# Setup moved off ScalarE and ahead, FFN weight splits in pieces of three experts, in an adaLN block on one Trainium2 chip

## The chip, the cores and the metric

The kernel runs on the 8 cores of one Trainium2 chip. Each core takes one sequence of the batch of eight and computes it alone; no core waits for another. The time is the device time of the slowest core, in microseconds (us). The instructions run on TensorE (PE; its weight loads are PEld), VectorE (DVE), ScalarE (ACT), GpSimd (POOL) and SyncE (SP, which here only starts DMAs).

## The reference

For each sequence x (512 tokens, 128 features), with a condition vector c:

```
mod = silu(c) @ wmod -> sa, ca, ga, sb, cb, gb           (128 each)
g*  = (2*(g* >= 0) - 1) * max(|g*|, 0.25)                for ga and gb
h   = layernorm(x) * (1 + ca) + sa
q   = gelu(rope(h @ wqr + bqr));  k = gelu(rope(h @ wkr + bkr))
v   = gelu(h @ wkv + bkv) @ wv + bv                      16 heads of 8
o   = causal softmax(q k^T / sqrt(8)) v
x   = x + ga * (o @ wo + bo)
h   = layernorm(x) * (1 + cb) + sb
s   = sigmoid(h @ gate_w^T);  the 8 best of 16 experts by s + bias,
      weights s / sum(s of the 8) * 2.826
y   = sum over experts of weight * (silu(h wg_e) * (h wu_e)) wd_e
      + the shared expert, always taken
x   = x + gb * y
```

## The kernel before, in words

Everything stays on chip. The 512 tokens are two halves of 256. The 16 heads are four quads of four; a quad's four heads sit on four lanes of 32 partitions. The program of each engine is a list of steps, and semaphores (`wait_ge`, `then_inc`) order steps of different engines. An engine runs its list strictly in order, so a step that waits holds up all that stands behind it.

Setup, the same on every run and written out by hand: the first layer norm on VectorE (`norm_stats`, three Newton steps for 1/sqrt, `normed`, which writes `xn` at L584), its transpose (L803) and `hT` (L598); four projections (L808) whose results `rotate` (L615) multiplies with the rope tables; Gelu on ScalarE into `qk` and `qk_hi`, and `qk_lo` as the difference (`low_part`, L621). Beside it GpSimd clears and fills tables: `sel` (L279, six casts of the identity), `ckv`, `mcol`, `k_stack`. Two of the modulation vectors per token feature (`mods` 2 and 3) and the two gates come from matmuls at L813 and L815; ScalarE copies them out of PSUM (L403 to L406) and `signed_gates` on VectorE makes the signed, clamped gates. GpSimd folds them into `wo` and `bo` (L296 to L300) and into the down weights (`gated_weights`, L314).

The FFN weights are used as a high and a low part: ScalarE writes the high part (`high_weights`, L457), GpSimd the difference (`low_weights`, L308). The 17 experts (the shared one first) are split in pieces of `PIECE` experts, gate and up weights apart.

From the first queries on, the order of all engines comes from a planner, `work_orders`: it knows each step's engine, an assumed length and what it needs, and picks at each moment the ready step with the longest way to the end, corrected by the table `FAVOUR`. The steps are: `queries`/`keys` (stack q and k of a quad with the selection matrices, L821/L822; ScalarE drains q, ScalarE and VectorE drain k for half 0, and `flat` drains the keys of the other half, which a DMA lays out), `row` (scores, L881, with the mask, L883; VectorE takes the row maxima, L664), `split` (GpSimd splits the maxima of a quad, L328/L330), `turn` (PE adds them to q, L892/L894, ScalarE copies out, L444), `cols` (transposed scores, L911), `exp` (L465), `mask` (GpSimd clears above the diagonal, L337), `attend` (L928), then an epilogue per half (`xs`, `back`, `norm`, `oT`, `wo`, `x1`, Newton, `normed`, `h2T`), `routes` with `scores`, `highest`, `combine` on VectorE, and 17 experts per half: `gate_up` (L990 to L992), `tanh` (L490), `gated` (L732), `hidden` (L741), `down` (L1002), `weigh` (L505), `sum` (L350). `warm` steps (L1028) and `keep_warm` are matmuls on zeros whose result is not used; they fill gaps that the planner sees. The scores of a `cols` group share four PSUM banks, so a group cannot start before the `exp` steps of the last group are done. Three more banks, later seven, go round among rows, turns and the FFN's products.

At the end VectorE adds the last expert to the sum (L780) once GpSimd has added the one before it.

## Time and profile before

| | us |
|---|---|
| median of three runs | 115.53 (115.44 to 115.79) |
| the profiled execution | 115.75 |
| its span on the slowest core (core 6) | 114.0 |
| its eight spans | 112.9 to 114.0 |
| PE busy | 106.2 (93%) |
| DVE busy | 83.6 (73%) |
| ACT busy | 79.4 (70%) |
| POOL busy | 67.6 (59%) |

The span runs from a core's first instruction to its last; 1.75 us of the execution lie around it. A busy PE is one with a matmul between its start and its modelled end, so the zero matmuls count as busy too. The granted clock is 1.0 over the whole span of core 6, the higher of TensorE's two levels. The waits of PE that the profile lists are short (none over 1.3 us, and 1.3 us in two waits at the first transposes is the largest sum); the long waits are those of ACT and POOL for PE's results.

### The profile page before, as it was taken

The numbers are of one execution on the slowest core, as the hardware profiler recorded it, in microseconds if no ns is written. First come the engines' busy times: TensorE is split into PE (matmuls) and PEld (weight loads), VectorE is DVE, ScalarE is ACT, GpSimd is POOL, SyncE is SP. The second block draws the span as 40 slices with busy tenths as digits, with TensorE's granted clock in tenths as the row PEclk, the third lists the DMA queues.
The fourth block names the chain that finished last, engine by engine and source line by source line (L and its number), as shares of the span: only waits on it lengthen the run. The fifth ranks groups of instructions, "written<-read, shape, count | busy, mean of one in ns | idle before, by whom it ended". The sixth has DMA issues, their size and how long they took to land.

```text
span 114.0 us, 2571 instructions; the slowest of 8 cores (112.9 to 114.0 us)
## 1 busy us (share of the span) xinstructions
PE 106.2 (93%) x871; PEld 77.6 (68%) x871; DVE 83.6 (73%) x224; ACT 79.4 (70%) x181; POOL 67.6 (59%) x108
## 2 busy tenths in 40 slices
PE   6995999899899999999999999999999999999960
PEld 2342435465576556666556878989999998999940
DVE  5488588599987797978995543968787698775842
ACT  5980049899999056772879796399658857888850
POOL 7535088662799979965041424068677736768570
PEclk9999999999999999999999999999999999999999
DMA  1999407960070000000000000000000001000001
GB/s 18 243 260 307 177 0 238 266 278 9 12 172 3 3 6 0 0 0 0 6 0 0 6 0 0 6 0 0 0 3 0 6 3 46 0 0 6 0 0 46
DMA packets 2632, 6.03 MB, mean 53 GB/s; under 512 B 411, under 2 KB 1852, under 8 KB 2236
## 3 DMA queue, kind: packets, MB, share of 16 engines
q1 hardware_dynamic: 2476, 5.75, 17.1%
q8 instruction: 7, 0.11, 0.4%
q10 hardware_dynamic: 144, 0.13, 0.4%
q14 instruction: 5, 0.04, 0.1%
HBM read 5.09 MB, written 0.26 MB: 47 GB/s over the span
## 4 chain that ended last, share of the span: by engine, by line
PE 73%; DVE 13%; ACT 4%; DMA 3%; issue 3%; POOLq 1%; POOL 1%; DVEq 0%; ACTq 0%
PE banks L1002 11%; PE banks L881 11%; PE banks L928 9%; PE banks L990 6%; PE banks L991 6%; PE banks L992 6%; PE banks L911 4%; DMA xt<-in_x 3%; PE banks L808 3%; PE banks L883 3%; PE banks L892 2%; DVE mx L664 2%; DVE hid L741 1%; DVE k_stack L641 1%; DVE xn L584 1%
## 5 line engine op out<-in xcount | busy, mean ns | idle before, releaser
L350 POOL TENSOR_TENSOR xt<-xt,qk 128x256 f32<-128x256 f32 x33 | 24.2, 734 | 16.4 <-ACT qk L505 10.7
L664 DVE TENSOR_REDUCE mx<-banks 128x1 f32<-128x512 f32 (+3 forms) x44 | 25.9, 636 | 4.1 <-PE banks L883 3.9
L465 ACT ACTIVATE probs<-banks 128x768 f32<-128x768 f32 (+1 forms) x24 | 19.9, 886 | 9.0 <-PE banks L911 8.7
L1002 PE MATMUL banks<-wd_raw,hid 128*128 128x128 f32 x136 | 20.9, 283 | 0.6 <-DVE hid L741 0.4
L505 ACT ACTIVATE qk<-banks,comb 128x128 f32<-128x128 f32 x62 | 18.7, 367 | 1.9 <-PE banks L1002 0.7
L732 DVE SCALAR_TENSOR_TENSOR qk<-qk,banks 128x256 f32<-128x256 f32 x34 | 14.1, 417 | 7.9 <-ACT qk L490 7.7
L1002 PEld LDWEIGHTS banks<-wd_raw,hid 128*128 128x128 f32 x136 | 17.6, 190 | 2.5 <-DVE hid L741 1.6
L490 ACT ACTIVATE qk<-banks 128x256 f32<-128x256 f32 x34 | 13.0, 387 | 8.5 <-PE banks L992 5.2
L881 PE MATMUL banks<-k_stack,q_stack 128*128 128x512 f32 (+1 forms) x44 | 18.0, 464 | 0.2 <-DVE mx L664 0.2
L741 DVE TENSOR_TENSOR hid<-qk,banks 128x256 f32<-128x256 f32 x34 | 14.1, 419 | 4.9 <-PE banks L1002 2.7
L337 POOL TENSOR_SCALAR_AFFINE_SELECT probs<-probs 128x512 f32<-128x512 f32 x16 | 9.8, 634 | 9.2 <-ACT probs L465 9.1
L990 PE MATMUL banks<-qk_hi,wg_hi 128*128 128x256 f32 x34 | 11.6, 342 | 0.0
L883 PE MATMUL banks<-mask_sb,identb 128*128 128x128 bf16 (+2 forms) x44 | 11.2, 254 | 0.0
L928 PE MATMUL banks<-probs,vpad 128*32 128x256 f32 (+1 forms) x192 | 11.1, 350 | 0.0
L790 PE MATMUL banks<-zeros 128*128 128x512 bf16 x31 | 9.7, 464 | 1.1 <-DVE zeros L542 1.1
L881 PEld LDWEIGHTS banks<-k_stack,q_stack 128*128 128x128 f32 x44 | 8.5, 193 | 2.5 <-DVE mx L664 1.5
L990 PE MATMUL banks<-qk_hi,wu_hi 128*128 128x256 f32 x34 | 9.5, 280 | 0.0
L992 PE MATMUL banks<-qk_hi,wu_hi 128*128 128x256 f32 x34 | 9.5, 280 | 0.0
L991 PE MATMUL banks<-qk_hi,wu_lo 128*128 128x256 f32 x34 | 9.5, 280 | 0.0
L992 PE MATMUL banks<-qk_hi,wg_hi 128*128 128x256 f32 x34 | 9.5, 279 | 0.0
L991 PE MATMUL banks<-qk_hi,wg_lo 128*128 128x256 f32 x34 | 9.5, 279 | 0.0
L883 PEld LDWEIGHTS banks<-mask_sb,identb 128*128 128x128 bf16 x44 | 4.2, 96 | 6.0 <-issue 3.0
(134 smaller groups left out, 206.6 us busy)
## 6 DMA issues: line engine op xcount, KB each, us to landing
wd_raw<-in_wd SPq DMA_DIRECT2D x1, 1088.0 KB, 10.2
wg_raw<-in_wg SPq DMA_DIRECT2D x1, 1088.0 KB, 7.6
wu_raw<-in_wu SPq DMA_DIRECT2D x1, 1088.0 KB, 9.9
trig_sb<-in_trig SPq DMA_DIRECT2D x1, 512.0 KB, 7.2
k_stack<-trig_sb SPq DMA_DIRECT2D x4, 128.0 KB, 2.4
proj_sb<-in_proj SPq DMA_DIRECT2D x1, 339.0 KB, 6.2
xt<-in_x SPq DMA_DIRECT2D x1, 256.0 KB, 4.0
mod_sb<-in_mod SPq DMA_DIRECT2D x1, 256.0 KB, 7.7
```

The lines of the kernel that those rows point to most:

```text
L350: pool.tensor_tensor(y, y, ye[:, n % 2, :], ALU.add).then_inc(pool_sum, 1)
L465: act.activation(probs[h][:, g % 2, pair, b * 2 * HT:b * 2 * HT + wide], banks[:, COL_BANK + 2 * i:COL_BANK + 2 * i + 2, 0:wide], ACT.Exp, ...
L505: ins = act.activation(ye[:, n % 2, cols], b_y(n)[:, cols], ACT.Copy, scale=comb[:, HN * h + t, e - 1:e])
L664: v.tensor_reduce(dst, tile_.rearrange("p (a c) -> p a c", a=dst.shape[1]), AX.X, ALU.max).then_inc(dve_rows, 1)
L741: v.tensor_tensor(hid[:, n % 2, :], th[:, n % 2, :], b_gu(n)[:, HT:2 * HT], ALU.mult).then_inc(dve_hid, 1)
L881: mm(dst, q_stack[:, g, m * P:cols], k_stack[:, g, heads[0]:heads[-1] + 1, 0:cols], start=True, stop=False, skip_group_check=True)
L883: mm(dst[:, :, m * P:cols], identb[:, :], mask_sb[:, :].rearrange("p (a c) -> p a c", a=1).broadcast_to([P, len(heads), P]), start=False, ...
L928: last = mm(b_attn[LANE * c:LANE * (c + 1), HT * gp + q0:HT * (gp + 1)], vpad[:, j, LANES * g + c, :], probs[h][:, g % 2, c, P_AT[h][j]:P_ ...
L990: mm(dst, hi[:, e, :], h2_hi[:, cols], start=(m == 0), stop=False, skip_group_check=True)
L991: mm(dst, lo[:, e, :], h2_hi[:, cols], start=False, stop=False, skip_group_check=True)
L992: last = mm(dst, hi[:, e, :], h2_lo[:, cols], start=False, stop=True, skip_group_check=True)
L1002: last = mm(b_y(n)[:, P * t:P * (t + 1)], hid[:, n % 2, P * t:P * (t + 1)], wd_gb[:, n % NF, :], start=True, stop=True)
```

## The change

1. Setup. GpSimd clears `ckv` and `mcol` before it fills `sel`, and fills `sel` only when the first layer norm is done (`dve_ln1`). ScalarE no longer copies the modulation vectors and gates; `signed_gates` on VectorE reads them from PSUM, and gives seven instructions instead of four. Four zero matmuls ahead of the first queries are gone. The second `low_part`, `signed_gates` and the folding of the gates (`folded`) are steps of the planner.
2. `PIECE` is 3 instead of 6: twelve high and twelve low parts and six gated pieces instead of six, six and three.
3. In the planner the low parts wait for the last split of maxima of half 0, and its table `FAVOUR` and some assumed lengths are new, which gives another order on every engine.
4. The sum before the last is made on VectorE instead of GpSimd.

```diff
-PIECE = 6
+PIECE = 3
...
@@ gpsimd
             pool.memset(k_stack[:, 1, :, :].bitcast(F32), 0.0).then_inc(pool_keys, 1)
+            pool.memset(ckv[:, :], 1.0).then_inc(pool_ones, 1)
+            pool.memset(mcol[:, :, :].bitcast(F32), 0.0).then_inc(pool_zero, 1)
             pool.wait_ge(pool_zero, 1)
             pool.wait_ge(proj_loaded, 16)
+            pool.wait_ge(dve_ln1, LN1_STEPS)
             ...
                     pool.tensor_copy(dst, src).then_inc(pool_sel, 1)
-            pool.memset(ckv[:, :], 1.0).then_inc(pool_ones, 1)
-            pool.memset(mcol[:, :, :].bitcast(F32), 0.0).then_inc(pool_zero, 1)
...
@@ scalar
-            act.wait_ge(pe_mods, 2)
-            act.activation(mods[:, 2:3], b_mod2[:, 0:1], ACT.Copy).then_inc(act_gates, 1)
-            act.activation(mods[:, 3:4], b_mod2[:, 1:2], ACT.Copy, bias=1.0).then_inc(act_gates, 1)
-            act.activation(gates[:, :, :], b_gates, ACT.Copy).then_inc(act_gates, 1)
-            act.activation(size[:, :, :], b_gates, ACT.Abs).then_inc(act_gates, 1)
...
@@ vector, signed_gates
-                dve.wait_ge(act_gates, 4)
-                v.tensor_scalar(sign[:, :, :], gates[:, :, :], 0.0, 2.0, ALU.is_ge, ALU.mult).then_inc(dve_gates, 1)
-                v.tensor_scalar(size[:, :, :], size[:, :, :], 0.25, None, ALU.max).then_inc(dve_gates, 1)
+                dve.wait_ge(pe_mods, 2)
+                v.tensor_copy(mods[:, 2:3], b_mod2[:, 0:1]).then_inc(dve_mods, 1)
+                v.tensor_scalar(mods[:, 3:4], b_mod2[:, 1:2], 1.0, None, ALU.add).then_inc(dve_mods, 1)
+                v.tensor_scalar(sign[:, :, :], b_gates, 0.0, 0.5, ALU.is_ge, ALU.subtract).then_inc(dve_gates, 1)
+                dve.wait_ge(dve_gates, 1)
+                v.tensor_tensor(size[:, :, :], sign[:, :, :], b_gates, ALU.mult).then_inc(dve_gates, 1)
                 dve.wait_ge(dve_gates, 2)
-                v.scalar_tensor_tensor(out=gates[:, :, :], in0=sign[:, :, :], scalar=-1.0, in1=size[:, :, :],
-                                       op0=ALU.add, op1=ALU.mult).then_inc(dve_gates, 1)
+                v.scalar_tensor_tensor(out=gates[:, :, :], in0=size[:, :, :], scalar=0.125, in1=sign[:, :, :],
+                                       op0=ALU.max, op1=ALU.mult).then_inc(dve_gates, 1)
                 dve.wait_ge(dve_gates, 3)
-                v.tensor_scalar(gates[:, 1, :], gates[:, 1, :], 0.5, None, ALU.mult).then_inc(dve_gates, 1)
+                v.tensor_scalar(gates[:, 0, :], gates[:, 0, :], 4.0, None, ALU.mult).then_inc(dve_gates, 1)
+                v.tensor_scalar(gates[:, 1, :], gates[:, 1, :], 2.0, None, ALU.mult).then_inc(dve_gates, 1)
...
@@ vector, end
-            dve.wait_ge(pool_sum, n)
+            dve.wait_ge(pool_sum, n - 1)
+            dve.wait_ge(act_ye, n)
+            y = y_sum[:, HN:NT, :].rearrange("p n e -> p (n e)")
+            v.tensor_tensor(y, y, ye[:, (n - 1) % 2, :], ALU.add).then_inc(dve_sum, 1)
+            dve.wait_ge(dve_sum, 1)
...
@@ tensor
             last.then_inc(pe_mods, 1)
-            keep_warm(4)
...
 FAVOUR = {
-    "flat": 23750, "gated_weights": 750, "high_weights": -9500, ...
+    "flat": 4500, "gated_weights": 8000, "latents": -20000, ...
...
@@ work_orders
-        split.append(add("act", 730, ("high_weights", j), landed[j % 2]))
-        split.append(add("pool", 1760, ("low_weights", j), split[-1]))
+        split.append(add("act", 400, ("high_weights", j), landed[j % 2]))
+        split.append(add("pool", 900, ("low_weights", j), split[-1], ("pool", ("split", 0, 3))))
```

What this does to the order, at three places. First ScalarE, from the last Gelu of the setup to the first keys, before (`q_stack` are the queries' copies, `ckv` the latents, `k_stack` the keys, `trig_sb` the flat keys):

```order
L400 ACTIVATE qk_hi<-probs 128x512
L403 ACTIVATE mods<-banks 128x1
L404 ACTIVATE mods<-banks 128x1
L405 ACTIVATE gates<-banks 128x256
L406 ACTIVATE mod_sb<-banks 128x256
L415 ACTIVATE q_stack<-banks 128x512 x2
L411 ACTIVATE ckv<-banks,proj_sb 32x512
L415 ACTIVATE q_stack<-banks 128x512 x2
L426 ACTIVATE k_stack<-banks,proj_sb 32x256 x4
L433 ACTIVATE trig_sb<-banks,proj_sb 128x256 x2
L519 ACT_TABLE_LOAD
```

and now:

```order
L403 ACTIVATE qk_hi<-probs 128x512
L408 ACTIVATE ckv<-banks,proj_sb 32x512
L412 ACTIVATE q_stack<-banks 128x512 x2
L423 ACTIVATE k_stack<-banks,proj_sb 32x256 x4
L430 ACTIVATE trig_sb<-banks,proj_sb 128x256 x2
L517 ACT_TABLE_LOAD
L517 ACTIVATE idle<-cs_cols 128x1
L412 ACTIVATE q_stack<-banks 128x512
L454 ACTIVATE wg_hi<-wg_raw 128x384
L412 ACTIVATE q_stack<-banks 128x512
```

The four gate copies are gone, the latents come first, and two quads' keys stand ahead of the third quad's queries.

Second VectorE, from the second low part to the keys of the third quad, before (`mod_sb` holds the gates' signs and sizes, `vpad` the values, `mx` the maxima):

```order
L621 TENSOR_TENSOR qk_lo<-qk,qk_hi 128x512 x2
L603 TENSOR_SCALAR mod_sb<-gates 128x256
L604 TENSOR_SCALAR mod_sb<-mod_sb 128x256
L606 SCALAR_TENSOR_TENSOR gates<-mod_sb 128x256
L610 TENSOR_SCALAR gates<-gates 128x128
L641 TENSOR_SCALAR k_stack<-banks,proj_sb 32x256 x4
L650 COPY vpad<-banks 128x8x4x8 x2
L664 TENSOR_REDUCE mx<-banks 128x4
L641 TENSOR_SCALAR k_stack<-banks,proj_sb 32x256 x2
L664 TENSOR_REDUCE mx<-banks 128x2 x2
L641 TENSOR_SCALAR k_stack<-banks,proj_sb 32x256 x2
```

and now, from the signs on (the two copies of `mods` stand ahead of them):

```order
L603 TENSOR_SCALAR mod_sb<-banks 128x256
L605 TENSOR_TENSOR mod_sb<-mod_sb,banks 128x256
L608 SCALAR_TENSOR_TENSOR gates<-mod_sb 128x256
L612 TENSOR_SCALAR gates<-gates 128x128
L613 TENSOR_SCALAR gates<-gates 128x128
L642 TENSOR_SCALAR k_stack<-banks,proj_sb 32x256 x4
L651 COPY vpad<-banks 128x8x4x8 x2
L665 TENSOR_REDUCE mx<-banks 128x4
L665 TENSOR_REDUCE mx<-banks 128x2 x2
L665 TENSOR_REDUCE mx<-banks 128x4
L665 TENSOR_REDUCE mx<-banks 128x2 x2
L642 TENSOR_SCALAR k_stack<-banks,proj_sb 32x256 x4
```

All six maxima of the first two quads stand ahead of the keys of the last two.

Third GpSimd, from the folded gates to the masks, before (`wd_raw` are the down weights, `mcol` the split maxima, `wg_lo` and `wu_lo` the low parts, `probs` the masks):

```order
L314 TENSOR_TENSOR wd_raw<-wd_raw,gates 128x768
L328 CAST mcol<-mx 128x8
L330 TENSOR_TENSOR mcol<-mx,mcol 128x8
L308 TENSOR_TENSOR wg_lo<-wg_raw,wg_hi 128x768
L328 CAST mcol<-mx 128x8
L330 TENSOR_TENSOR mcol<-mx,mcol 128x8
L308 TENSOR_TENSOR wu_lo<-wu_raw,wu_hi 128x768
L328 CAST mcol<-mx 128x8
L330 TENSOR_TENSOR mcol<-mx,mcol 128x8
L308 TENSOR_TENSOR wg_lo<-wg_raw,wg_hi 128x768
L328 CAST mcol<-mx 128x8
L330 TENSOR_TENSOR mcol<-mx,mcol 128x8
```

and now, from the second pair of gated pieces on:

```order
L315 TENSOR_TENSOR wd_raw<-wd_raw,gates 128x384 x2
L329 CAST mcol<-mx 128x8
L331 TENSOR_TENSOR mcol<-mx,mcol 128x8
L315 TENSOR_TENSOR wd_raw<-wd_raw,gates 128x384
L315 TENSOR_TENSOR wd_raw<-wd_raw,gates 128x256
L329 CAST mcol<-mx 128x8
L331 TENSOR_TENSOR mcol<-mx,mcol 128x8
L338 AFFINE_SELECT probs<-probs 128x4x128 x2
L329 CAST mcol<-mx 128x8
L331 TENSOR_TENSOR mcol<-mx,mcol 128x8
L309 TENSOR_TENSOR wg_lo<-wg_raw,wg_hi 128x384
L338 AFFINE_SELECT probs<-probs 128x4x128 x2
```

No low part stands among the four splits of half 0 any more; gated pieces stand there in their place, and the low parts follow between the masks.

## Rows read from the trace of the kernel before

**Rows 1.** Spans of two cores (microseconds; clock is the mean granted TensorE clock).
```profile
core 4: 112.9 us, clock 0.993
...
core 6: 114.0 us, clock 1.000
```

**Rows 2.** Timeline of core 4, then of core 6 (start, length, engine, line, operands, count, [idle before]).
```profile
9.81 0.81 DVE L598 TENSOR_SCALAR hT<-banks,mods 128x512 f32<-128x512 f32 x1 [0.50 <-PE banks L803]
...
10.92 0.81 DVE L598 TENSOR_SCALAR hT<-banks,mods 128x512 f32<-128x512 f32 x1 [0.50 <-PE banks L803]
```

**Rows 3.** Timeline of core 6, first layer norm and what GpSimd does beside it.
```profile
4.82 0.87 DVE L561 BATCH_NORM_STATS2 stats<-xt 128x6 f32<-128x128 f32 x4 [1.67 <-DMA xt<-in_x]
...
7.62 1.48 POOL L279 CAST sel<-proj_sb 128x128 fp32r<-128x128 f32 x6 [3.27 <-DMA proj_sb<-in_proj]
...
8.46 1.96 DVE L584 TENSOR_SCALAR xn<-xt,mv,rstd 128x128 f32<-128x128 f32 x4
...
9.04 0.52 POOL L281 MEMSET ckv<- 33x512 f32 x1
...
9.50 0.52 POOL L282 MEMSET mcol<- 128x512 f32 x1
```

**Rows 4.** Timeline of core 3, the same scaling of x.
```profile
8.41 1.10 DVE L584 TENSOR_SCALAR xn<-xt,mv,rstd 128x128 f32<-128x128 f32 x4
```

**Rows 5.** Timeline of core 1, the core on which x arrives last.
```profile
5.25 0.87 DVE L561 BATCH_NORM_STATS2 stats<-xt 128x6 f32<-128x128 f32 x4 [2.12 <-DMA xt<-in_x]
...
9.09 1.10 DVE L584 TENSOR_SCALAR xn<-xt,mv,rstd 128x128 f32<-128x128 f32 x4
```

**Rows 6.** Chain that ended last, four pieces (start, length, what).
```profile
17.55 0.86 PE banks L790 x4
...
18.41 0.23 PE banks L821
...
34.60 0.45 PE banks L911 x7
...
62.77 0.18 PE banks L990
```

**Rows 7.** Timeline of core 6, from the second low part to the first exponentials.
```profile
18.29 0.69 DVE L621 TENSOR_TENSOR qk_lo<-qk,qk_hi 128x512 fp32r<-128x512 f32 x1 [0.40 <-ACT qk_hi L400]
...
18.91 1.09 ACT L415 ACTIVATE q_stack<-banks 128x512 fp32r<-128x512 f32 x2
...
21.84 2.05 DVE L641 TENSOR_SCALAR k_stack<-banks,proj_sb 32x256 fp32r<-32x256 f32 x4 [1.23 <-PE banks L822]
...
26.35 1.29 DVE L664 TENSOR_REDUCE mx<-banks 128x2 f32<-128x512 f32 x2
...
32.97 1.53 ACT L465 ACTIVATE probs<-banks 128x768 f32<-128x768 f32 x2
```

**Rows 8.** Groups by form (busy, mean ns): weight splits, a two-input VectorE sum from SBUF.
```profile
L308 POOL TENSOR_TENSOR wg_lo<-wg_raw,wg_hi 128x768 fp32r<-128x768 f32 x2 | 3.6, 1816 | 0.0
...
L308 POOL TENSOR_TENSOR wg_lo<-wg_raw,wg_hi 128x640 fp32r<-128x640 f32 x1 | 1.6, 1557 | 0.0
...
L457 ACT ACTIVATE wg_hi<-wg_raw 128x768 fp32r<-128x768 f32 x2 | 1.7, 848 | 0.0
...
L457 ACT ACTIVATE wg_hi<-wg_raw 128x640 fp32r<-128x640 f32 x1 | 0.7, 743 | 0.0
...
L692 DVE TENSOR_TENSOR qk_hi<-hT,qk_hi 128x256 fp32r<-128x256 f32 x2 | 0.9, 426 | 1.2 <-ACT qk_hi L477 1.2
```

**Rows 9.** Busy time by stretch (us, then PE, PEld, DVE, ACT, POOL, each with its count).
```profile
31.60:62.60 31.00, 30.87 (x334) 19.68 (x334) 25.48 (x59) 20.86 (x33) 20.69 (x31) 1.00 0.07 16
...
87.00:95.00 8.00, 7.79 (x65) 7.21 (x63) 6.30 (x25) 5.91 (x19) 4.84 (x8) 1.00 0.01 3
```

**Rows 10.** Timeline of core 6, the end.
```profile
109.60 1.59 POOL L350 TENSOR_TENSOR xt<-xt,qk 128x256 f32<-128x256 f32 x2 [0.42 <-ACT qk L505]
...
111.22 0.61 DVE L780 SCALAR_TENSOR_TENSOR xn<-banks,comb,xt 128x128 f32<-128x128 f32 x2 [1.41 <-POOL xt L350]
```

More of the change, by code:

```diff
@@ L369, in _ @@
             for step in orders["pool"]:
-                if step[0] == "split":
+                if step[0] == "fold":
+                    folded()
+                elif step[0] == "split":
                     split_max(*step[1:])
@@ L743, in _ @@
             for step in orders["dve"]:
-                if step[0] == "row":
+                if step[0] == "low":
+                    low_part(step[1])
+                elif step[0] == "gates":
+                    signed_gates()
+                elif step[0] == "row":
                     row_max(*step[1:])
@@ L1009, in values @@
                 pe.wait_ge(wv_loaded, 16)
[L1010 removed]
+                pe.wait_ge(dve_mods, 4)
+                pe.wait_ge(dve_gates, 2)
                 for n in range(NT):
@@ L1070 @@
 FAVOUR = {
-    "flat": 23750, "gated_weights": 750, "high_weights": -9500, "keys": 29750, "latents": 6500, "low_weights": -30750,
-    "queries": 179000, "sum": 62250, "values": 18000, "weigh": -16000, ("attend", 0): -1000, ("attend", 1): -28750,
-    ("col", 0): 20750, ("col", 1): -16000, ("cols", 0): -79750, ("cols", 1): -41000, ("epilogue", 0): 5750,
-    ("epilogue", 1): 103250, ("exp", 0): -3750, ("exp", 1): -2000, ("experts", 0): 40000, ("experts", 1): 5750,
-    ("mask", 0): -14000, ("mask", 1): 19000, ("route", 0): -2500, ("route", 1): -65000, ("row", 0): -3250, ("row", 1): 250,
-    ("split", 0): 750, ("turn", 0): 4250, ("turn", 1): 12750, ("xs", 0): -1250,
+    "flat": 4500, "gated_weights": 8000, "latents": -20000, "low_weights": 4000, "queries": 9500, "sum": -3500,
+    "values": -3250, "weigh": 65500, ("attend", 1): 2000, ("col", 0): -46250, ("col", 1): -3750, ("cols", 0): 7250,
+    ("cols", 1): 27500, ("epilogue", 0): 107750, ("epilogue", 1): 107250, ("exp", 0): 22000, ("exp", 1): 20750,
+    ("experts", 0): -1750, ("experts", 1): 45250, ("mask", 0): 500, ("mask", 1): 16750, ("route", 0): -40250,
+    ("route", 1): -6500, ("row", 0): -24250, ("row", 1): -17000, ("split", 0): 14750, ("turn", 0): -21500,
+    ("turn", 1): 44250, ("xs", 0): 8750,
 }
@@ L1124, in work_orders @@
     laid = {}
+    low = add("dve", 700, ("low", 1))
+    signed = add("dve", 1750, ("gates",))
+    folded = add("pool", 2200, ("fold",), signed)
     for g in range(QUADS):
@@ L1127, in work_orders @@
         act_q = add("act", 480, ("queries", g), pe_q)
-        pe_k = add("pe", 430, ("keys", g), pe_q)
+        pe_k = add("pe", 430, ("keys", g), pe_q, low)
         act_k = add("act", 720, ("keys", g), pe_k, act_q)
@@ L1132, in work_orders @@
     flat = add("sp", 5000, ("keys",), act_k)
-    ckv = add("act", 660, ("latents",), ("act", ("queries", 0)))
-    pe_v = add("pe", 872, ("values",), ("pe", ("keys", 0)), ckv)
+    ckv = add("act", 660, ("latents",))
+    pe_v = add("pe", 872, ("values",), ("pe", ("keys", 0)), ckv, signed)
     dve_v = add("dve", 660, ("values",), pe_v)
@@ L1155, in first_epilogue @@
         at = add("act", 270, ("oT", h), at)
-        at = add("pe", 430, ("wo", h), at)
+        at = add("pe", 430, ("wo", h), at, folded)
         joined[h] = add("dve", 1540, ("x1", h), at)
```

32 lines of the change are left out of this document (16 added, 16 removed).

## The prediction

> **What bounds the kernel now.** I read the spans of the cores first, then the chain that ended last, then the timeline at its joints. Two cores compared give the main finding: core 4 starts `hT` at 9.81 and has a span of 112.9 us, core 6 starts it at 10.92 and has 114.0 [rows 1, 2]. The difference in the span (1.1) is the difference in the start of `hT` (1.11). All that follows is one rigid piece of 103.1 us, and what comes ahead of `hT` counts in full, on the core where it is latest.
>
> Within the rigid piece the chain is PE's. From 31.6 to 62.6 us PE shows 30.87 of 31.00 us busy, while DVE has 25.5, ACT 20.9 and POOL 20.7 [rows 9]. Gaps there are small, and some are filled with zero matmuls, so the row tells only that there is little left to remove behind the first `cols` groups; what can be gained is to have PE's work start earlier or with fewer fillers, and that only if the feeding engines keep up.
>
> **Ahead of hT.** On core 6 the four scalings of x (L584) take 1.96 us, beside the end of the casts and the memsets of `ckv` and `mcol`; on core 3, where those were further on, the same four take 1.10 us, and on core 1 1.10 [rows 3 to 5]. So 0.86 us of core 6 is contention. The change takes all three kinds of GpSimd instruction out of that stretch: the memsets follow the first two on GpSimd at once, while VectorE has its statistics, and the casts wait for the layer norm. The Newton steps, too, lose some 0.1 us of delay. Core 6 would start `hT` at 10.92 - 0.86 - 0.1 = 9.96. But the slowest core counts. Core 1, whose x arrives last (first statistics at 5.25 against 4.82), already has the fast scaling; only its Newton steps were slowed, and I take 0.3 us off its start of the scaling, 9.09, as from the statistics to the scaling it needs 3.84 us and core 6 needs 3.64, of which 0.1 is delay [rows 3, 5]. Its `hT` then starts at 8.79 + 1.10 + 0.5 = 10.39; the 0.5 is core 6's, from the end of the last scaling at 10.42 to 10.92 [rows 2, 3]. The slowest `hT` moves from 10.92 to 10.39: **-0.53 us** (bounds 0, if the contention only changes its place, and -0.96, if no core has a late x).
>
> The casts now run beside `hT` (L598, read from PSUM). No row has that pair. If they blocked it as the memsets blocked the scalings it would cost up to 0.86; if not, nothing. The rotation (PSUM input too) is not in question, the casts' 1.48 us [rows 3] being over by then. I take 0. The Trainium skill (SBUF — State Buffer, "Who interferes with whom") says that a VectorE instruction with at most one SBUF input outside the two-port modes does not contend with GpSimd, and that the shared pair is otherwise held for a whole instruction. By that rule hT stays clear and the scalings are freed; the 1.96 against 1.10 us agrees with its second half, and by the rule the term is the same -0.53.
>
> **From the queries to the first cols groups.** The four zero matmuls hold PE until 18.41 (0.86 us, from 17.55 [rows 6]); without them PE can begin the queries up to 0.5 us earlier. But ScalarE copies the queries from 18.91 on [rows 7], behind its four gate copies, and in the new order the latents stand in their place; I leave the start of the copies at 18.9, so the queries by themselves gain nothing. What gains is the order behind. VectorE makes seven gate instructions from 19.0, the end of its second low part [rows 7], to about 20.9: two tiny ones of about 0.15, three of 0.42 each as L692's 426 ns for 256 columns [rows 8], two of 0.2, small gaps. The first keys on VectorE then start at 20.9 against 21.84 [rows 7], 0.94 earlier. Then it has, before its last key of half 0, eight key instructions (four in 2.05, so 4.1), the values (0.8) and six maxima (0.65 each, from two in 1.29) [rows 7]: 20.9 + 8.8 = 29.7. ScalarE copies the last flat keys until 30.4, does three high pieces and starts the first exponential.
>
> A high piece of 768 columns takes 848 ns, of 640 743 ns, so 128 columns 105 ns and a fixed 218 ns; a piece of 384 takes 0.53 us by that, and 0.43 from start to start, as successive pieces overlap by about 0.1 [rows 8]. So ScalarE starts the first exponentials at 30.4 + 1.3 = 31.7, against 32.97 [rows 7]: 1.27 us earlier, and the second `cols` group, which needs their banks, moves from 34.60 [rows 6] to about 33.3. This is a gain of 1.3 us on PE, with the same set of steps behind it.
>
> **Where it is given back.** After that point the new order is tighter on the feeders. Walking it with the durations of the rows, PE waits about 0.5 us for the banks of the third `cols` group (two exponentials of 0.76 us [rows 7] behind two high pieces and a turn), 0.25 for the fourth, and about 0.1 at some turns: 0.85. The piece size adds work: six more high pieces at 0.22 of fixed time are 1.3 us of ScalarE; a low piece of 768 takes 1816 ns, of 640 1557 ns, so 259 ns per 128 columns and 262 fixed, a piece of 384 1.04 us, and nine more pieces of this kind on GpSimd (six low, three gated) are 2.4 us [rows 8]. ScalarE has 10 us and GpSimd 10 us free in 31 [rows 9], which hides it on average, not at each joint. I keep **-0.6 us** of the 1.3 (bounds -1.5, if PE is never kept waiting, and +1.2, if the joints wait twice what I walked and the low parts behind split (1,0) add to it).
>
> The Trainium skill (VectorE: DVE Perf Modes, "The TRN2 errata — SBUF-src ops pay a fixed extra latency per instruction") states 224 cycles of 1.2 GHz for such a ScalarE instruction, 0.19 us, near the row's 0.22. By the page the six pieces would cost 1.1 us of ScalarE, by the row 1.3.
>
> **FFN.** Its matmuls are the same. From 87.00 to 95.00, where the second half's routing sits on VectorE, PE shows 7.79 of 8.00 [rows 9], and the new order has the same queue of steps with one `down` less ahead of the last `back` step. **-0.1** (bounds ±0.6).
>
> **The tail.** GpSimd adds the last two sums in 1.59 us, 109.60 to 111.19, the first ending at 110.33, and VectorE's last add starts at 111.22 [rows 10]. Now VectorE adds the second sum itself, 0.43 us [rows 8] from about 110.40, then its last add at 110.87. **-0.35** (bounds -0.2 and -0.5).
>
> **The sum.** 0.53 + 0.6 + 0.1 + 0.35 = 1.58, say 1.6: the profiled execution of 115.75 (span 114.0 and 1.75 around it) becomes 114.15. It lay 0.2 above the median of the runs, 115.53, which becomes **113.9**.
>
> **The rivals.**
> - *PE keeps the whole lead.* If no joint waits, the lead of 1.3 and the 0.2 of fewer fillers and switches stay: 0.53 + 1.5 + 0.1 + 0.35 = 2.5, 113.0. For it speaks the slack of the feeders [rows 9]; against it, that the exponentials and PE alternate on the same four banks.
> - *The lead is lost in half 0's groups and only the ends count.* 0.53 + 0.35 = 0.9, 114.6. ScalarE's high pieces stand in twos and threes between exponentials; one extra wait of a piece per group is enough.
> - *Slower, by the queue of low parts.* Behind split (1,0) stand six low pieces, 6.2 us at 1.04, then split (1,1), then three more, 3.1 us, then the masks of group (1,0). Before, one piece of 1.56 stood there. I have split (1,0) at about 43 and the maxima of quad (1,1) at 48.4, so the split comes at 49.3, with PE's next turn wanted at 49.6. It decides when GpSimd is over 0.3 us later than that: each us from there on is one on PE, and again at the masks. With 2.5 us of lateness, from two-input contention on the low parts, the gain of 1.6 turns into a loss: 116.4.
> - *The setup change does nothing on the slowest core* (casts slow hT as much as the scalings are freed): 0.6 + 0.1 + 0.35 = 1.05, 114.5.
>
> **Chances.** Forecast 0.42, whole lead 0.20, only the ends 0.14, setup without effect 0.11, slower 0.13. The likeliest case's own range is 113.4 to 114.4. The range for 8 in 10 goes to the whole lead's lower side and leaves most of the slow case out: 112.6 to 115.5. A measurement of this kernel tells about 0.3% from no change, 0.35 us. Faster by more: all of the first four cases but 0.04, which fall short, so 0.83; within: those 0.04 and 0.02 of the slow case, 0.06; slower: the other 0.11.
>
> **What would show it.** Right: four scalings in 1.1 us on every core and `hT` at 10.4 or earlier on the latest; `hT` itself still 0.81; VectorE's first keys 9 to 10 us after hT's start, not 10.9; the second `cols` group 22.9 us after hT's start where it was 23.7; last add 0.35 us nearer to PE's end. Wrong: PE idle or zero matmuls at turn (1,1) or at the masks of (1,0), `hT` over 1 us, a first `gate_up` later than 51.85 us after hT's start (now 62.77 - 10.92 [rows 2, 6]). The forecast fails upward if the low parts on GpSimd take over 1.2 us a piece, downward if PE shows no wait from 33 to 45 us.

## The result: 0.7% slower

| | before | after |
|---|---|---|
| median of 15 runs each, us | 115.79 (115.44 to 117.6) | 116.67 (115.94 to 118.13) |
| ratio after to before | | 1.0073, 95% interval 1.0051 to 1.0095 |
| profiled execution, us | 115.75 | 116.55 |
| its span, slowest core | 114.0, core 6 | 114.8, core 7 |
| from the start of `hT` to the span's end, a core at full clock | 103.1 | 104.1 |

In some runs of either kernel a core has a lower granted clock and the run is longer; the medians take in all runs, the ratios leave out the slowest of these.

The forecast was 113.9 with a range to 115.5: the sign was wrong and the range missed. The chance that I had put on slower was 0.11.

The changed kernel's profile: the spans of two cores and their mean granted clock.

```profile
core 1: 113.4 us, clock 0.999
...
core 7: 114.8 us, clock 0.993
```

Its timeline, `hT` on core 1, then the scalings of x and `hT` on core 7 (start, length, engine, line, operands, count, [idle before]):

```profile
9.28 0.81 DVE L596 TENSOR_SCALAR hT<-banks,mods 128x512 f32<-128x512 f32 x1 [0.50 <-PE banks L812]
...
9.07 1.10 DVE L582 TENSOR_SCALAR xn<-xt,mv,rstd 128x128 f32<-128x128 f32 x4
10.67 0.81 DVE L596 TENSOR_SCALAR hT<-banks,mods 128x512 f32<-128x512 f32 x1 [0.50 <-PE banks L812]
```

Every core shows the four scalings in 1.10 or 1.11 us (1.96 on core 6 before [rows 3]) and `hT` in 0.81. Core 1 starts `hT` at 9.28, core 7 at 10.67, as its x came late (first statistics at 5.55, against 4.82 to 5.25 in [rows 3, 5]). 113.4 - 9.28 and 114.8 - 10.67 are both 104.1: the piece behind `hT` is rigid again, but 1.0 us longer than in [rows 1, 2].

The next rows are core 7's, from the gates to the second `cols` group, with the last pair of exponentials ahead of it.

```profile
20.54 2.04 DVE L642 TENSOR_SCALAR k_stack<-banks,proj_sb 32x256 fp32r<-32x256 f32 x4
...
31.19 1.52 ACT L462 ACTIVATE probs<-banks 128x768 f32<-128x768 f32 x2
...
32.81 0.45 PE L919 MATMUL banks<-qm_stack,k_stack 32*128 32x256 f32 x8
...
63.53 0.36 PE L998 MATMUL banks<-qk_hi,wg_hi 128*128 128x256 f32 x1
```

The first keys on VectorE start 9.87 us after `hT` (10.92 before), the second `cols` group 32.81 - 10.67 = 22.14 (23.68 before [rows 2, 6]). The lead of 1.54 us was there, and more of it than forecast. But the first expert's `gate_up` starts 63.53 - 10.67 = 52.86 after `hT`. The kernel before, core 6, in the same view:

```profile
62.61 0.34 PE L990 MATMUL banks<-qk_hi,wg_hi 128*128 128x256 f32 x1
```

62.61 - 10.92 = 51.69 (the 62.77 of [rows 6] is the chain's, another view), so it comes 1.17 later. Where does it go? From the second `cols` group to the first `gate_up` both kernels do the same matmuls on PE, the changed one with one zero matmul more. Busy time of this stretch (us, then PE, PEld, DVE, ACT, POOL), before on core 6, then the change on core 7:

```profile
34.60:62.61 28.01, 28.01 (x311) 17.65 (x311) 22.82 (x55) 17.87 (x28) 17.77 (x28) 1.00 0.01 2
```

```profile
32.81:63.53 30.72, 29.41 (x312) 17.73 (x312) 24.13 (x55) 20.07 (x35) 20.18 (x34) 1.00 0.05 11
```

The same work takes 2.71 us longer. 1.31 of that is idle time of PE, which had none before. The other 1.40 is busy time: a matmul that starts late, but before the modelled end of the one ahead, leaves no gap. Where these 1.40 arise isn't shown.

PE's waits from 43 to 63 us (engine, line, for what: total, times, longest):

```profile
PE banks L889 <- DVE mx L665: 0.9, 1, 0.9
PE banks L966 <- ACT oT L467: 0.3, 1, 0.3
```

So 0.9 of the 1.31 us are one wait for VectorE's row maxima, 0.3 one for ScalarE's copy of `oT` in the early epilogue. What VectorE and GpSimd had done up to that wait:

```profile
48.50 0.42 DVE L685 TENSOR_TENSOR xt<-xn,banks 128x256 f32<-128x256 f32 x1 [0.35 <-PE banks L966]
48.96 0.49 DVE L559 BATCH_NORM_STATS2 stats<-xt 128x6 f32<-128x128 f32 x2
...
49.76 0.17 DVE L564 TENSOR_SCALAR root<-mv 128x2 f32<-128x2 f32 x1
49.96 0.61 DVE L566 TENSOR_SCALAR rstd<-root 128x2 int32<-128x2 int32 x1
50.49 0.68 DVE L665 TENSOR_REDUCE mx<-banks 128x1 f32<-128x512 f32 x1
51.09 0.56 DVE L573 TENSOR_TENSOR root<-rstd 128x2 f32<-128x2 f32 x1
51.68 0.55 DVE L575 SCALAR_TENSOR_TENSOR root<-root 128x2 f32<-128x2 f32 x1
...
52.34 2.68 DVE L665 TENSOR_REDUCE mx<-banks 128x1 f32<-128x512 f32 x5
54.93 0.15 DVE L573 TENSOR_TENSOR root<-rstd 128x2 f32<-128x2 f32 x1
...
49.82 0.73 POOL L309 TENSOR_TENSOR wu_lo<-wu_raw,wu_hi 128x256 fp32r<-128x256 f32 x1
51.00 1.22 POOL L338 TENSOR_SCALAR_AFFINE_SELECT probs<-probs 128x512 f32<-128x512 f32 x2 [0.45 <-ACT probs L462]
```

`x1` of half 0 is added at 48.50 (before: 5 us later, at 53.48), and with it the statistics and the first Newton step stand ahead of the rows that PE needs. Three of their small operations take 0.55 to 0.61 us, where one takes 0.15 at 54.93. The first and the last end as a GpSimd instruction ends: 49.96 + 0.61 = 50.57, low part 49.82 + 0.73 = 50.55; 51.68 + 0.55 = 52.23, masks 51.00 + 1.22 = 52.22. The one between ends at 51.65, about where the first of the two masks does (51.00 + 0.63).

The tail, last sum on GpSimd, the added one on VectorE, last add (in [rows 10]: 110.33, the end of the first of the two sums, to 111.22, 0.89 us; now 111.49 to 111.99, 0.50):

```profile
110.77 0.72 POOL L351 TENSOR_TENSOR xt<-xt,qk 128x256 f32<-128x256 f32 x1 [0.42 <-ACT qk L503]
...
111.53 0.42 DVE L784 TENSOR_TENSOR xt<-xt,qk 128x256 f32<-128x256 f32 x1 [0.54 <-POOL xt L351]
111.99 0.61 DVE L789 SCALAR_TENSOR_TENSOR xn<-banks,comb,xt 128x128 f32<-128x128 f32 x2
```

### The profile page after: what moved, and what is told of

The parts are those of the page before. It is cut to its first block, busy times and chain, and to the rows that moved or that the text cites. A ratio compares the mean times of both kernels' runs of the same rounds, so it can differ in the third digit from the quotient of the medians.

```text
span 114.8 us, 2578 instructions; the slowest of 8 cores (113.3 to 114.8 us)
## 1 busy us (share of the span) xinstructions
PE 105.7 (92%) x863; PEld 76.5 (67%) x863; DVE 83.8 (73%) x228; ACT 80.0 (70%) x183; POOL 68.3 (59%) x116
## 4 chain that ended last, share of the span: by engine, by line
PE 60%; DVE 20%; ACT 6%; issue 4%; DMA 4%; POOL 2%; POOLq 1%; DVEq 0%
PE banks L1010 11%; PE banks L889 9%; PE banks L936 8%; PE banks L998 6%; PE banks L999 5%; PE banks L1000 5%; DMA xt<-in_x 4%; PE banks L919 4%; PE banks L891 2%; DVE hid L742 2%; ACT probs L462 2%; DVE stats L559 2%; DVE k_stack L642 2%; DVE mx L665 2%; DVE qk L733 2%
## 5 line engine op out<-in xcount | busy, mean ns | idle before, releaser
L351 POOL TENSOR_TENSOR xt<-xt,qk 128x256 f32<-128x256 f32 x32 | 23.5, 736 | 16.9 <-ACT qk L503 11.9
L742 DVE TENSOR_TENSOR hid<-qk,banks 128x256 f32<-128x256 f32 x34 | 14.0, 419 | 4.1 <-PE banks L1010 2.3
L936 PE MATMUL banks<-probs,vpad 128*32 128x256 f32 (+1 forms) x192 | 11.6, 350 | 0.0
L799 PE MATMUL banks<-zeros 128*128 128x512 bf16 x27 | 8.0, 445 | 1.1 <-DVE zeros L540 1.1
```

Source lines behind the costliest of these rows:

```text
L351: pool.tensor_tensor(y, y, ye[:, n % 2, :], ALU.add).then_inc(pool_sum, 1)
L742: v.tensor_tensor(hid[:, n % 2, :], th[:, n % 2, :], b_gu(n)[:, HT:2 * HT], ALU.mult).then_inc(dve_hid, 1)
L936: last = mm(b_attn[LANE * c:LANE * (c + 1), HT * gp + q0:HT * (gp + 1)], vpad[:, j, LANES * g + c, :], probs[h][:, g % 2, c, P_AT[h][j]:P_ ...
```

## The experiments

Each kernel is compared with the kernel before on the same chip; the chips differ from one group of runs to the next. A name with a_ starts from the changed kernel, one with b_ from the kernel before. Two distances are read in every trace: from the start of `hT` to the first hidden product of the experts (L741 before, L742 after), and from `hT` to the span's end. Both are free of the time at which x arrives. They are taken from cores at full clock, a range where such cores differ.

| kernel | ratio to before | `hT` to first hidden, us | `hT` to end, us |
|---|---|---|---|
| before | 1 | 53.5 | 103.1 |
| after | 1.0073 | 54.7 | 104.1 |
| b_pool | 0.9937 | 53.6 | 103.1 |
| b_tail | 0.9941 | 53.55 | 102.7 to 102.8 |
| b_pool_tail | 0.9925 | 53.55 | 102.7 (die 1) |
| a_oldorder | 0.9920 | 53.6 | 102.8 (cores 2 to 7) |
| a_lowmem | 1.0014 | 53.9 to 55.2 | 103.3 to 104.6 |
| a_lowtiny | 0.9995 | 53.9 to 54.1 | 103.2 to 103.5 (die 1) |
| a_lnlate | none | 55.6 to 56.2 | 105.0 to 105.7 |
| a_epilate | 1.0199 | 55.8 to 56.2 (die 1) | 105.2 to 105.7 (die 1) |
| a_lowearly | 1.0073 | 54.6 to 54.9 | 104.0 to 104.3 (without core 2) |
| a_lowgap | 0.9981 | 53.9 to 54.3 | 103.2 to 103.7 |
| b_piece3b | 1.0068 | 54.35 to 54.4 | 103.9 to 104.1 |
| b_lowlate | 1.0220 | 56.05 | 105.6 to 105.7 |

### The good parts alone

b_pool: the kernel before, on GpSimd `ckv` and `mcol` cleared early and the six casts into `sel` behind the layer norm.

> Only the GpSimd part of the setup, in the kernel before: memsets of ckv and mcol first, casts of sel behind the first layer norm. Theory P (the contention ahead of hT is real, and the slowest core is then one whose x arrives late): four scalings 1.10 us on every core, hT at 3.54 + 1.10 + 0.5 us after x, everything behind it unchanged at 103.1 us; faster by 0.2 to 0.5 us (ratio 0.996 to 0.998). Rival Q (the casts only move the contention onto hT or the rotation): hT over 0.9 us or the rest over 103.2 us, ratio 1.000.

Measured: 115.4 us against 116.12, ratio 0.9937 (0.9915 to 0.9959); 1.10 or 1.11 us for the scalings on all eight cores; 103.1 from `hT`. The gain is real, all of it ahead of `hT`, and larger than the 0.2 to 0.5 us expected.

b_tail: the kernel before, with the last sum but one made on VectorE.

> Only the tail in the kernel before: the sum before the last on VectorE. Expected by my term: 0.35 us faster (ratio 0.997), the last add 0.35 to 0.4 us nearer to the end of PE's last down. Rival: VectorE's sum is no faster than GpSimd's path, ratio 1.000.

Measured: ratio 0.9941 (0.9898 to 0.9983), 102.7 to 102.8 from `hT` to the end instead of 103.1: 0.35 us by the trace.

b_pool_tail: both.

> The kernel before with two of the change's parts and nothing else: on GpSimd the selection copies wait for LN1 behind both early memsets, and the last second-half sum is added on VectorE. The order, the pieces of six and the gates on ScalarE stay. Alone the two parts measured 0.9937 and 0.9941 of the kernel before; one shortens the start, the other the tail, and nothing is shared between them. Theory (the parts are good and the loss of the full change is in its order and its low parts): they add, ratio 0.988, 114.4 us against 115.8, hT at 10.4 or earlier on every core and the piece from hT to the end 102.7 instead of 103.1. Rival (what is gained at the front is given back when both are there, because the whole kernel is bound by something at a fixed time): ratio 0.993 or above.

Measured: 115.46 us against 116.33, ratio 0.9925 (0.9901 to 0.9948), 102.7 from `hT`. The sum of the two ratios (0.988) is not reached; what b_pool's ratio and b_tail's trace gave, 0.73 + 0.35 = 1.08 us, would be 0.9907, inside the interval. The tail's own ratio had said more than its trace.

### The changed code in the old order

a_oldorder: the changed kernel with `PIECE = 6`, the planner and table of before, and

```diff
+    orders["dve"][:0] = [("low", 1), ("gates",)]
+    orders["pool"].insert(0, ("fold",))
```

> The changed kernel's code with the order of work, the weight pieces of six experts and the order of low parts of the kernel before, word for word (on VectorE the low part of t 1 and the gates stand ahead of everything else, on GpSimd the folded weights do). So it has every part of the setup change and the tail, and none of the new order. Theory (the loss is in the new order): as fast as the kernel before with the two GpSimd and tail parts, or better by the four ScalarE copies saved: ratio 0.985 to 0.990, and the piece from hT to the end 102.2 to 102.9. Rival A (the gates on VectorE, or the missing four warming matmuls, cost the time): 0.995 or above, with first keys on VectorE no earlier than 10.9 us after hT. Rival B (the pieces of three were part of the gain): same as theory here, so it is not told apart by this run.

Measured: 115.41 against 116.33, ratio 0.9920 (0.9889 to 0.9951); 53.6 and 102.8. So the code of the setup and the tail is worth 0.8%, as much as b_pool_tail and less than the 1.0 to 1.5% expected: the gates on VectorE and the four missing zero matmuls cost nothing and gain nothing that these runs can tell. Its VectorE row, core 2, `hT` at 10.38:

```profile
20.00 0.22 DVE L613 TENSOR_SCALAR gates<-gates 128x128 f32<-128x128 f32 x1
21.16 2.05 DVE L642 TENSOR_SCALAR k_stack<-banks,proj_sb 32x256 fp32r<-32x256 f32 x4 [0.95 <-PE banks L830]
```

The gates were done at 20.22, and the keys had to wait 0.95 us for PE: they start 10.78 after `hT`. In the kernel before VectorE had been free 1.23 us ahead of its keys too [rows 7]. That keys came at 9.87 in the changed kernel was the new order on PE, not the gates. And what separates 0.992 from 1.007 is the order, the pieces and the low parts' place.

### Which part of it

a_lnlate: the changed kernel, with the statistics and the first Newton step of half 0 behind row (1,2,6) on VectorE; the add stays.

> The changed kernel with one thing moved on VectorE: the statistics and the first Newton step of half 0's second norm stand behind the row (1,2,6) instead of ahead of row (1,2,1)/(1,2,2); the residual add stays. Theory A (PE idles 1.2 us at 47 to 54 us because VectorE does these, blocked by GpSimd's low parts, while rows wait for their maxima): idle gone, 0.8 to 1.2 us faster than the changed kernel, ratio to before 0.998 to 1.001. Rival B (the late split (1,1) behind six low pieces sets the pace): no more than 0.3 us gained, ratio about 1.006.

a_epilate: the changed kernel, with the whole epilogue of half 0, `wo` on PE too, where the kernel before has it (`later("pe", ("wo", 0), ("row", 1, 3, 0))`, and so for `x1`, the Newton steps and `normed`).

> The changed kernel, in which only the first half's epilogue is put where the kernel before has it: TensorE's output projection of half 0 behind row (1,3,0) instead of behind row (1,2,0), and on VectorE the residual add with its statistics behind row (1,3,0), the three Newton steps each a row later and the scaling behind row (1,3,4); banks follow the new sequence. Nothing is left out. Theory Place (the early epilogue puts 3.2 us of VectorE work ahead of rows that TensorE needs): the wait of 0.90 us at 53 us goes, gate_up 0 comes 0.9 us earlier after hT, ratio to before 0.999. Rival Backlog (VectorE has as much to do between 43 and 63 us wherever the block stands, since the second half's rows wait for nothing else): the wait turns up behind the new place, at 56 to 60 us, as in the run where the norm alone went later; ratio 1.007 or above.

Measured: both are worse than the change, 55.6 to 56.2 us to the first hidden product. a_epilate has 118.65 us, ratio 1.0199 (1.015 to 1.0247). The six runs of a_lnlate scatter from 117.6 to 130.2 and gave no ratio, so it goes by its trace. PE's waits from 30 to 68 us, core 2 of a_lnlate, then core 2 of a_epilate:

```profile
PE banks L905 <- DVE mx L668: 0.9, 1, 0.9
...
PE banks L894 <- DVE mx L668: 0.6, 1, 0.6
```

```profile
PE banks L909 <- DVE mx L685: 1.3, 3, 0.5
PE banks L993 <- DVE mx L685: 0.3, 1, 0.3
```

The wait at 53 us is gone in both, and more comes back later: 0.9 and 0.6 in a_lnlate, 0.4, 0.3, 0.5 and 0.3 in a_epilate, all but the 0.4 behind the new place. My theory of the place fell: an epilogue that stands early isn't the cause by itself. Nor is stretching the only way to make PE wait: ahead of the 0.9 in a_lnlate the norm's small operations take 0.16 or 0.17 each, beside an idle GpSimd, but eight of them stand in front of the maxima.

a_lowmem: each low part is two GpSimd memsets of its columns instead of the difference; low parts of the experts' weights are left out (zero).

> The changed kernel with each low part replaced by two memsets of the same tile, about the same time on GpSimd but reading nothing (the low parts are zero, so that part of the products is left out). Theory A1 (two SBUF inputs on VectorE are blocked by a GpSimd instruction that reads SBUF): the small norm steps take 0.16 us instead of 0.56 to 0.61, 0.8 to 1.2 us faster than the changed kernel. Rival A2 (any GpSimd instruction blocks, or VectorE's order alone is to blame): the same small steps still long, or short with the idle time of PE still over 0.8 us; ratio 1.005 or more. A memset may itself block the scalings, which are of the two-port kind.

Measured: 116.48 us, ratio 1.0014 (0.9986 to 1.0041). Better by 0.6% than the change, but on seven cores PE still waited 0.7 us, and three small operations took 0.40 to 0.59: the first as a memset ended (core 6: 49.90 + 0.40 = 50.30, memset 49.96 + 0.31 = 50.27), the others, pushed on by it, beside the masks. The eighth, core 5, is a test within the run: same kernel, same order. One operation of the norm with the masks, core 6, then core 5:

```profile
51.19 0.59 DVE L578 SCALAR_TENSOR_TENSOR root<-root 128x2 f32<-128x2 f32 x1
...
51.13 1.22 POOL L341 TENSOR_SCALAR_AFFINE_SELECT probs<-probs 128x512 f32<-128x512 f32 x2 [0.86 <-ACT probs L465]
```

```profile
49.95 0.16 DVE L578 SCALAR_TENSOR_TENSOR root<-root 128x2 f32<-128x2 f32 x1
...
50.12 1.22 POOL L341 TENSOR_SCALAR_AFFINE_SELECT probs<-probs 128x512 f32<-128x512 f32 x2 [0.81 <-ACT probs L465]
```

On core 5 the memset held the first operations up by 0.07 us only, this one ran ahead of the masks, and the next met them (0.61). It lost 0.52 us in all where core 6 lost 0.23 + 0.43 + 0.39 = 1.05. PE's wait is gone there, and the first hidden product comes at 53.9, on the others at 54.5 to 55.2.

a_lowtiny: from the third piece on a low part is a memset of 8 columns, and the experts read the first two pieces' low parts.

> The changed kernel, with each low part from the third piece on replaced by a GpSimd memset of 8 columns, and the experts reading the low parts of the first two pieces instead: the low parts of the later experts are left out of the computation. Order, ring of banks, maxima and all of VectorE's work stay. So GpSimd has no queue of low parts (about 9 us of 1.00 us each behind the first half's last split) and no work beside VectorE's small norm operations at 49 to 52 us (0.55 to 0.61 us instead of 0.16). Theory Order (VectorE's norm block stands five microseconds earlier and five rows of maxima sooner in the queue): the wait of TensorE at 53 us goes from 0.90 to 0.5 at least, since 1.3 us of stretched VectorE operations go, and 0.5 of the loss of 1.5 us stays: ratio to before 0.998 to 1.002. Theory Contention (GpSimd's work is the cost): the whole wait goes and so does the loss since hT: ratio 0.993 or below, piece from hT to the end 102.9. The run with memsets in place of the low parts (1.0014) had the stretched operations too (0.40, 0.59, 0.55).

Measured: 116.1 against 116.33, ratio 0.9995 (0.9972 to 1.0018), 53.9 to 54.1. With no low part there, PE's wait at 53 us is gone, and 0.8 us of the 1.2 are back on the best cores. The wait went as one theory had it; the ratio is the other's, as the rest of the loss stayed. The tenth of the `cols` groups shows the place: it starts 49.9 us after `hT` before, 51.0 in the change, 50.2 here; the seventh at 41.0 in the change and here. So the 0.8 us is lost between the seventh and the eighth (45.4 against 44.6), at that wait.

a_lowearly: two low parts are moved ahead, behind gated_weights 5 and split (0,2).

> The changed kernel with two of GpSimd's twelve low parts put into its idle time ahead: the first behind gated_weights 5, the second behind split (0,2). The other ten move up behind them; nothing else is moved and nothing left out. GpSimd had 1.53 and 1.03 us idle there, so its last low part ends 1.5 to 2 us earlier, at 48.5 to 49 us instead of 50.55, before VectorE's small norm operations at 50 to 52 us. Theory Contention: these (0.61, 0.56 and 0.55 us) take 0.16 to 0.2 again, TensorE's wait of 0.90 us at 53 us goes to 0.3 or less, the first hidden product of the experts comes 53.9 to 54.1 us after hT instead of 54.7, ratio to before 0.999 to 1.002. Rival Order: the wait stays above 0.6 and the ratio at 1.005 or above.

Measured: 116.89 against 115.78, ratio 1.0073 (1.0044 to 1.0102). It tells nothing on the theory, since the move failed: GpSimd's idle time only went elsewhere (0.83 and 1.27 us ahead of masks), its last low part still ended 39.8 us after `hT` (before the move 39.9), and the norm's operations were still 0.61, 0.56 and 0.55. It showed something else; see the last section.

a_lowgap: three low parts are moved back, and nothing is left out.

```diff
+        for low, behind in ((9, ("mask", 1, 0, 1, 1)), (10, ("low_weights", 9)), (11, ("split", 1, 2))):
...
```

> The changed kernel with the last three of GpSimd's twelve low parts moved alone: two behind the last mask of (1,0), where GpSimd had been idle for 3.9 us, the third behind split (1,2). So no low part runs beside VectorE's norm of half 0 between 49.7 and 51 us; the masks of (1,0) at 51.0 to 52.2 us stay. Nothing is left out. With tiny low parts (whose rows of VectorE there took 0.17, 0.15, 0.16 and once 0.62 beside the mask) TensorE's wait of 0.90 us was gone and the first hidden product of the experts came 53.87 us after hT instead of 54.72. Theory Beside (what costs is the low part beside the norm): this kernel does as well: the wait at 53 us 0.2 us or less, first hidden product 53.8 to 54.1 us after hT, piece from hT to the end 103.3 instead of 104.1, ratio to before 0.998 to 1.002. Rival Queue or amount (the twelve low parts cost wherever behind the first half they stand, because a split or mask waits behind them, or memory traffic slows VectorE as a whole): the wait stays at 0.6 or more, ratio 1.004 or above.

Measured: 115.52 against 115.79, ratio 0.9981 (0.9960 to 1.0001). Core 4, VectorE and GpSimd:

```profile
48.59 0.17 DVE L569 TENSOR_SCALAR rstd<-root 128x2 int32<-128x2 int32 x1
...
49.27 0.15 DVE L576 TENSOR_TENSOR root<-rstd 128x2 f32<-128x2 f32 x1
49.45 0.16 DVE L578 SCALAR_TENSOR_TENSOR root<-root 128x2 f32<-128x2 f32 x1
49.65 0.62 DVE L580 SCALAR_TENSOR_TENSOR rstd<-root,rstd 128x2 f32<-128x2 f32 x1
...
49.62 1.22 POOL L341 TENSOR_SCALAR_AFFINE_SELECT probs<-probs 128x512 f32<-128x512 f32 x2 [2.78 <-ACT probs L465]
50.81 1.00 POOL L312 TENSOR_TENSOR wu_lo<-wu_raw,wu_hi 128x384 fp32r<-128x384 f32 x1
```

The operations beside an idle GpSimd take 0.15 to 0.17; the one that meets the masks takes 0.62. So 0.46 us are lost there, on every core, instead of 0.44 + 0.41 + 0.39 = 1.24, and the difference, 0.78, is what the first hidden product gains on this core (53.9 against 54.7; 54.3 on the core that gains least). PE's wait is gone on all cores, the tenth `cols` group starts 50.1 after `hT`. Three low parts of twelve in another place are worth 0.9% of the kernel by the two ratios, 1.07 us, though GpSimd does the same work.

b_lowlate: the kernel before, with the six low parts moved behind split (0,3) and later, and the last gated piece behind them.

> The kernel before, with its six low parts moved alone: all behind the first half's last split of maxima, two behind masks of half 0, two behind split (1,1), one behind masks of (1,0), one behind split (1,2), gated_weights 2 last. Order elsewhere, pieces of six, the setup and the tail as before. GpSimd's queue then runs until about 57 us, beside VectorE's norm of half 0 (root and rstd, 0.15 to 0.17 us each, at 54.7 to 57.4 us). Theory Contention: four to eight of those small operations take 0.4 to 0.6 us, VectorE's maxima of the last rows come 1 us later or more, and since TensorE has no idle time from 43 to 62.6 us in this kernel, a part of it shows: the hidden product of the first expert 53.9 to 54.5 us after hT instead of 53.5, ratio 1.003 to 1.010. Rival (a low part costs only where the norm stands early, as the new order has it): no change since hT, ratio 0.998 to 1.002. If split (1,2) is late behind a low part, TensorE's turn (1,2) or its attends wait instead, which the trace tells apart.

Measured: 118.41 against 115.78, ratio 1.0220 (1.0199 to 1.0242), 56.05 to the first hidden product. The expected loss was up to 1.0%; it is 2.2%. Core 6, VectorE and GpSimd:

```profile
54.52 1.13 DVE L573 TENSOR_SCALAR root<-mv 128x2 f32<-128x2 f32 x1
55.68 1.48 DVE L575 TENSOR_SCALAR rstd<-root 128x2 int32<-128x2 int32 x1
...
54.06 1.56 POOL L315 TENSOR_TENSOR wu_lo<-wu_raw,wu_hi 128x640 fp32r<-128x640 f32 x1
55.58 1.56 POOL L321 TENSOR_TENSOR wd_raw<-wd_raw,gates 128x640 f32<-128x640 f32 x1
```

and PE's waits from 34 to 68 us:

```profile
PE banks L888 <- DVE mx L671: 1.4, 2, 1.0
PE banks L899 <- POOL mcol L337: 0.7, 1, 0.7
```

54.52 + 1.13 = 55.65 and 55.68 + 1.48 = 57.16, beside GpSimd's ends 54.06 + 1.56 = 55.62 and 55.58 + 1.56 = 57.14. In the kernel before the first of these operations is 0.17 us at 54.74. So two instructions of 0.17 us took 2.6 us, one beside a low part, one beside the gated piece, and this is the change's own idea put on the old order: with pieces of five and six experts it costs more, as a single GpSimd instruction is longer. The 0.7 us in which PE waits for `mcol` is the queue's: a split behind a low part. So both mechanisms are real; by PE's waits the first cost more (1.4 against 0.7).

b_piece3b: the kernel before with pieces of three, order unchanged, each step two steps in its place. A first version, b_piece3, did not build and has no time.

> The kernel before with the experts' weights split in pieces of three instead of six and nothing else: each high, low and gated step is two steps in the same place (the first half's second gate piece stands with the first up piece). It adds six instructions on ScalarE and nine on GpSimd at about 0.15 to 0.2 us of fixed cost each, some 1 and 1.5 us of busy time in stretches where both have idle time. Theory (pieces of three cost nothing): ratio 0.998 to 1.002. Rival (the finer pieces are what costs 0.3 us in the experts' stage or before): ratio 1.003 or above.

Measured: 116.6 against 115.79, ratio 1.0068 (1.0049 to 1.0088), 54.35. Core 1, ScalarE, from the fourth piece to the first exponentials:

```profile
30.15 0.52 ACT L461 ACTIVATE wu_hi<-wu_raw 128x384 fp32r<-128x384 f32 x1
...
30.83 0.53 ACT L461 ACTIVATE wg_hi<-wg_raw 128x384 fp32r<-128x384 f32 x1
...
33.31 0.38 ACT L448 ACTIVATE qm_stack<-banks 128x256 fp32r<-128x256 f32 x1
33.58 1.52 ACT L469 ACTIVATE probs<-banks 128x768 f32<-128x768 f32 x2
```

Six pieces stand between the first turn's copy and the second, 33.31 - 30.83 = 2.48 us, where three pieces of five and six experts took 2.10 in the kernel before. With the piece that my copy has ahead of the first turn, the first exponentials start 22.63 us after `hT` instead of 22.05 ([rows 2, 7]: 32.97 - 10.92), and the 0.6 is never made up (0.8 at the first hidden product): ScalarE is on the path there. The rival held; "pieces cost nothing" fell in the old order. What they cost in the new one, where the table puts them in twos between exponentials, wasn't run.

## Why the prediction was wrong

- **Ahead of hT: -0.53.** Right in kind and a little small: the GpSimd part alone gave 0.0063 of 116.12, 0.73 us, with nothing changed behind `hT`. `hT` was not slowed by the casts. The sign "10.4 or earlier on the latest core" missed in the profile, 10.67, because x came 0.3 us later than on any core before; from the first statistics it is 5.12 us where the sum has 5.14.
- **To the second cols group: 22.9 us after hT.** 22.14. The lead was 1.54 where 1.3 was worked out. The reason given was wrong in one part: VectorE's gates end no earlier than before, and its wait for PE ahead of the keys, the 1.23 in [rows 7], was left out. First keys came at 9.87 because PE's new order took that wait away.
- **Where it is given back: -0.6 kept.** This is the step that failed. The sum let 0.7 us of the lead go; 2.7 went. `gate_up` came 1.17 us later than before, at the bound of +1.2 that I had named and put too little weight on. "The same set of steps behind it" held: from the second `cols` group on PE does the same matmuls (311, now 312). What was mis-sized is what keeps PE waiting on the way. I had added up waits of PE for exponentials and turns, and none for VectorE. And I asked of GpSimd's queue only who waits for it, not what stands beside it on VectorE: 1.24 us of stretching ahead of maxima that PE had no slack for. Where it falls to about 0.5 (a_lowgap, core 5 of a_lowmem) PE's wait of 0.9 is gone and up to 0.8 of the 2.7 are back; where it is 1.05 (the rest of a_lowmem) the wait is 0.7. Of the other 1.9, 0.3 is the wait for `oT`; how the rest divides among order and pieces stays open. The groups between say little by themselves: at the fourth the change is 4.7 us ahead (27.14 against 31.85 after `hT`), at the fifth 0.8, as other steps stand between them.
- **FFN: -0.1.** From the first hidden product to the end the piece went from 103.1 - 53.5 = 49.6 to 104.1 - 54.7 = 49.4, of which the tail is 0.35 to 0.4: the experts' stage is 0.15 to 0.2 longer, within the bounds, sign wrong.
- **The tail: -0.35.** 0.35 to 0.39.
- **The slower rival**, 116.4 at 0.13, hit the time, not the place, and so by luck. Split (1,1) was not late (PE's turn shows no wait); the price was paid in VectorE's norm. It deserved more: I had the pair in hand, scalings of 1.96 beside GpSimd against 1.10 alone [rows 3, 4], and used it at the front alone. The Trainium skill (SBUF — State Buffer, "Who interferes with whom") says that the shared pair is held for a whole instruction; the small norm operations ending with GpSimd's, at 55.65 and 55.62, agree.

Account, in us: -0.7 (front) -0.35 (tail) +0.8 to +0.9 (low parts and masks beside the norm) +0.3 to +0.4 (rest of order and pieces up to the experts) +0.2 (experts) gives +0.25 to +0.45. The eight runs in which all cores kept their clock have a median of 116.34, 0.55 above the 115.79 of before. The rest, 0.3 of the 0.88, comes with the seven runs in which a core's clock was low, below. Of the 0.6 us by which a_lowgap still trails a_oldorder behind `hT` (103.4 against 102.8), I know only a part: on six cores PE waits 0.2 to 0.5 us for the keys' DMA, which the new order wants earlier; the two cores without that wait need 103.2. What the pieces add there stays open.

The versions that beat both kernels are b_pool_tail and a_oldorder, 0.8% faster than before and 1.5% faster than the change.

## What to carry to other kernels

When work moves on GpSimd, list what VectorE does in the same microseconds, and look for short operations from SBUF to SBUF there: each can last as long as the GpSimd instruction beside it. Put long GpSimd work beside VectorE's PSUM readers instead (five maxima took 2.67 us beside two low parts in a_lowgap, and 2.67 without in a_lowtiny), and cut it short where it must stand. And measure the hand-written edits apart from a new order: here two edits were worth 0.8% and the order that came with them cost 1.5%.
